# First attention: value products in plain fp32, with one copy of the transposed probabilities

**Profiler page.** The page is one execution under the profiler, slowest core; times in us unless marked ns, Lnnn a source line. Parts: engine busy times, 40 slices in busy tenths (PEclk is TensorE's granted clock), DMA queues, the critical chain, the costliest instruction groups (busy, mean ns, idle before and its releaser), DMA issues. The chain is left out here.

```text
span 2566.8 us, 38348 instructions
## 1 busy us (share of the span) xinstructions
PE 2350.3 (92%) x13466; PEld 1948.2 (76%) x13466; DVE 1532.0 (60%) x3006; ACT 1203.6 (47%) x2533; POOL 864.2 (34%) x991
## 2 busy tenths in 40 slices
PE   5589689989988987998999999999999999998999
PEld 3466356667666766886888898989898888987787
DVE  6456867766776667432566666666656566666421
ACT  1345356556665662322554554545454544544311
POOL 1022445443544440012353525353443525321000
PEclk8699899999999998999999999999999999999999
DMA  4022011101111013101001010101001010001200
GB/s 146 17 79 92 17 54 54 50 17 58 50 55 49 22 38 101 39 26 46 5 9 42 9 42 9 42 9 38 13 1 42 9 42 9 9 9 50 87 17 17
DMA packets 63682, 97.66 MB, mean 38 GB/s; under 512 B 6923, under 2 KB 35339, under 8 KB 61963
## 3 DMA queue, kind: packets, MB, share of 16 engines
q1 hardware_dynamic: 53706, 77.45, 9.3%
q10 hardware_dynamic: 9792, 17.83, 2.2%
HBM read 83.46 MB, written 15.99 MB: 39 GB/s over the span
## 5 line engine op out<-in xcount | busy, mean ns | idle before, releaser
L2189 POOL TENSOR_SCALAR a_prob<-a_prob,a_rec 128x768 f32<-128x768 f32 x256 | 232.5, 908 | 587.1 <-DVE a_rec L2459 587.1
L2353 ACT ACTIVATE a_ph<-psum 128x768 fp32r<-128x768 f32 x256 | 207.8, 812 | 430.9 <-PE psum L2230 430.9
L2464 DVE TENSOR_TENSOR a_pl<-psum,a_ph 128x768 fp32r<-128x768 f32 x256 | 245.0, 957 | 116.7 <-ACT a_ph L2353 116.3
L2453 DVE TENSOR_REDUCE a_nmax<-psum 128x1 f32<-128x768 f32 x256 | 244.3, 954 | 55.0 <-PE psum L87 53.8
L87 PE MATMUL psum<-a_ph,a_vh 128*128 128x256 f32 x768 | 234.5, 305 | 10.5 <-DVE a_ol L2470 9.6
L2346 ACT ACTIVATE a_prob<-psum,a_nmax 128x768 f32<-128x768 f32 x256 | 229.7, 897 | 17.7 <-DVE a_nmax L2453 17.5
L87 PE MATMUL psum<-a_ph,a_vl 128*128 128x256 f32 x768 | 216.8, 282 | 0.0
L87 PE MATMUL psum<-a_pl,a_vh 128*128 128x256 f32 x768 | 216.8, 282 | 0.0
L2230 PE MATMUL psum<-ident,a_prob 128*128 128x128 f32 x1536 | 211.0, 273 | 5.4 <-DVE a_pl L2464 2.8
L2230 PEld LDWEIGHTS psum<-ident,a_prob 128*128 128x128 f32 x1536 | 178.7, 140 | 22.9 <-issue 10.7
L87 PE MATMUL psum<-a_kh,a_qh 128*128 128x384 f32 x512 | 173.6, 339 | 1.4 <-DVE a_ql L2478 1.4
(11 more groups left out here) (297 smaller groups left out, 6396.4 us busy)
## 6 DMA issues: line engine op xcount, KB each, us to landing
a_raw<-in_group SPq DMA_DIRECT2D x8, 2048.0 KB, 9.7
a_raw<-in_group SPq DMA_DIRECT2D x8, 1536.0 KB, 7.6
g_wl<-dequantised SPq DMA_DIRECT2D x22, 512.0 KB, 3.6
dq_v<-in_nf ACTq DMA_DIRECT2D x35, 256.0 KB, 2.8
dequantised<-dq_turned ACTq DMA_DIRECT2D x33, 256.0 KB, 2.1
a_raw_o<-in_wo SPq DMA_DIRECT2D x16, 512.0 KB, 3.6
ix_raw<-in_idx_wq SPq DMA_DIRECT2D x16, 256.0 KB, 2.8
g_wl<-dequantised SPq DMA_DIRECT2D x44, 48.0 KB, 2.6
```

The source lines that it names most:

```text
L2189: nc.gpsimd.tensor_scalar(prob[:, v % 2, :], prob[:, v % 2, :], rec[:, v % 2:v % 2 + 1], 1.0, ALU.mult, ALU.mult).then_inc(normed, 1)
L2353: nc.scalar.activation(key_tiles(ph[:, (v // 2) % 2, :, (v % 2) * P:(v % 2 + 1) * P]), turned_banks, ACT.Copy).then_inc(pt_hi, 1)
L2453: nc.vector.tensor_reduce(nmax[:, s:s + 1], c.psum[:, 2 * s:2 * s + 2, 0:HK], mybir.AxisListType.XY, ALU.max, negate=True).then_inc(maxed, 1)
L2464: nc.vector.tensor_tensor(key_tiles(pl[:, m, :, cols]), turned_banks, f32(key_tiles(ph[:, m, :, cols])), ALU.subtract).then_inc(pt_lo, 1)
```

**Timings so far.**

| | before |
|---|---|
| median of 3 runs | 2566.42 us (2566.06 to 2567.48) |
| the profiled execution's own time | 2568.57 us |
| its span in the trace | 2566.8 us |
| granted TensorE clock, mean | 0.969 |
| busy over the span: PE / DVE / ACT / POOL | 92% / 60% / 47% / 34% |
| busy in 660 to 740 us (inside the first attention): PE / DVE / ACT / POOL | 72.10 / 54.49 / 50.11 / 36.62 us of 80 |
| granted clock in 660 to 740 us | 1.00 |

**Reference program.**

```python
scores = (einsum('bhqd,bhkd->bhqk', q_nope, k_nope) + einsum('bhqd,bhkd->bhqk', q_pe, k_pe)) * QKD ** (-0.5)
...
scores = jnp.where(mask[:, None], scores, -jnp.inf)
attn = jax.nn.softmax(scores, axis=-1)
out = jnp.einsum('bhqk,bhkd->bqhd', attn, v).reshape(b, s, H * VD)
return out @ o_w
```

**Change tried.** The split of the values (`VH`, `VL`) at the end of `latents` and the split of the transposed probabilities go. `weigh` takes the values and the probabilities as they are, by one plain fp32 product of 256 columns in place of three passes of 256 columns; the plain product of 128 columns beside it stays. ACT copies both banks of transposed probabilities with one instruction of 768 columns in place of two of 512 and 256, and DVE's subtraction is left out, so PE waits for ACT's copy (`pt_in`) where it waited for DVE's (`pt_lo`).

```diff
@@ latents, ScalarE and VectorE @@
-                act.wait_ge(v_base, TT + 1)
-                nc.scalar.activation(c.VH[:, :, :], c.V[:, :, :], ACT.Copy).then_inc(v_hi, 1)
...
-                dve.wait_ge(v_hi, 1)
-                nc.vector.tensor_tensor(c.VL[:, :, :], c.V[:, :, :], f32(c.VH[:, :, :]), ALU.subtract).then_inc(v_hi, 1)
@@ attention0 @@
-        p0h, p0l, p1 = sb("p0h", [P, 2, 2, S], F32R), sb("p0l", [P, 2, 2, S], F32R), sb("p1", [P, 2, 2, P])
+        turned_p = sb("turned_p", [P, 2, 2 * (S + P)])
+        p0 = lambda s, h: turned_p[:, s, h * S:(h + 1) * S]
+        p1 = lambda s, h: turned_p[:, s, 2 * S + h * P:2 * S + (h + 1) * P]
...
                 def weigh(g, u):
                     n, b = g * NU + u, u % B
-                    pe.wait_ge(pt_lo, n + 2)
+                    pe.wait_ge(pt_in, n + 2)
                     pe.wait_ge(o_lo, n + 2)
                     for h in range(2):
                         cols = slice(64, 192) if h == 0 else slice(0, 128)
-                        vh, vl, v = (x[:, 2 * b, cols] for x in (c.VH, c.VL, c.V))
-                        passes(pe, PO[:, 0:S], three(vh, vl, p0h[:, u % 2, h, :], p0l[:, u % 2, h, :]), start=h == 0,
-                               stop=False)
-                        last = pe.matmul(PO[:, P:S], c.V[:, 2 * b + 1, cols], p1[:, u % 2, h, :], start=False,
-                                         stop=h == 1)
+                        pe.matmul(PO[:, 0:S], c.V[:, 2 * b, cols], p0(u % 2, h), start=h == 0, stop=False)
+                        last = pe.matmul(PO[:, P:S], c.V[:, 2 * b + 1, cols], p1(u % 2, h), start=False, stop=h == 1)
                     last.then_inc(pv_done, 1)
...
@@ ScalarE, in a unit @@
-                        nc.scalar.activation(p0h[:, u % 2, :, :].rearrange("p h s -> p (h s)"), PT0, ACT.Copy
-                                             ).then_inc(pt_hi, 1)
-                        nc.scalar.activation(p1[:, u % 2, :, :].rearrange("p h s -> p (h s)"), PT1[:, 0:2 * P], ACT.Copy
-                                             ).then_inc(pt_hi, 1)
+                        nc.scalar.activation(turned_p[:, u % 2, :], c.banks(4, 2)[:, 0:2 * (S + P)], ACT.Copy
+                                             ).then_inc(pt_in, 1)
@@ VectorE, in a unit @@
-                        dve.wait_ge(pt_hi, n * 2 + 2)
-                        flat = lambda ap: ap.rearrange("p h s -> p (h s)")
-                        nc.vector.tensor_tensor(flat(p0l[:, s, :, :]), PT0, flat(f32(p0h[:, s, :, :])), ALU.subtract
-                                                ).then_inc(pt_lo, 1)
```

More of the change, by code:

```diff
@@ L962, in latents @@
         turned_part, u_ready, u_turned, u_hi, u_lo = sem("part"), sem("u"), sem("u_turned"), sem("u_hi"), sem("u_lo")
-        v_base, v_hi, iw_done, k_full = sem("v"), sem("v_hi"), sem("iw"), sem("k_full")
+        v_base, iw_done, k_full = sem("v"), sem("iw"), sem("k_full")
         KV0, KP0, IK0, IW0 = Q_RANK, Q_RANK + KV_RANK, Q_RANK + KV_RANK + ROPE, PROJ - IDX_H
@@ L1396, in attention0 @@
         recd, recd_seen, normed = sem("recd"), sem("recd_seen"), sem("normed")
-        pt_hi, pt_lo, pv_done, o_hi, o_lo = sem("pt_hi"), sem("pt_lo"), sem("pv"), sem("o_hi"), sem("o_lo")
+        pt_in, pv_done, o_hi, o_lo = sem("pt_in"), sem("pv"), sem("o_hi"), sem("o_lo")
         projected, added, w_part = sem("projected"), sem("added"), sem("w_part")
@@ L1558, in turn @@
                     pe.wait_ge(normed, n * 4 + 4)
-                    pe.wait_ge(pt_lo, n + 1)
+                    pe.wait_ge(pt_in, n + 1)
                     s = u % 2
@@ L1583, in output @@
                     if t == 0:
-                        pe.wait_ge(pt_lo, g * NU + (NU + 1))
+                        pe.wait_ge(pt_in, g * NU + (NU + 1))
                     if t == 2:
@@ L1669, in _ @@
                 act.sem_inc(exped, 8)
+                act.sem_inc(pt_in, 1)
                 act.wait_ge(tables, 32)
@@ L1783, in _ @@
                 dve.sem_inc(recd, 2)
-                dve.sem_inc(pt_lo, 1)
                 dve.sem_inc(o_lo, 2)
@@ L2588, in macaron @@
                 c.V = sb(l0, "V", [P, TT, 192])
-                c.VH, c.VL = sb(l0, "VH", [P, TT, 192], F32R), sb(l0, "VL", [P, TT, 192], F32R)
                 c.IW, c.mask = sb(l0, "IW", [P, TT, IDX_H]), sb(l0, "mask", [P, B, P + S], BF16)
```

**After the run.** Run time stayed within half a per cent, down by 0.19%.

| | before | after |
|---|---|---|
| median of 14 runs | 2566.63 us (2563.21 to 2568.62) | 2561.61 us (2559.96 to 2563.17) |
| the profiled execution's own time | 2568.57 us | 2560.45 us |
| its span in the trace | 2566.8 us | 2558.6 us |
| granted TensorE clock, mean | 0.969 | 0.971 |
| busy time PE / DVE / ACT | 2350.3 / 1532.0 / 1203.6 us | 2354.5 / 1492.2 / 1197.5 us |

The ratio after to before is 0.9981, with a 95% interval of 0.9973 to 0.9989: faster by 5 us, or by 2.8 to 6.9 us. The two profiled executions lie 8.2 us apart, more than the medians. Part of that was there before any changed instruction: PE's first matmul already starts 1.3 us earlier after, and the transposes just ahead of the change 1.1 us. So stages are compared by lengths inside one trace, not by the two spans.

The account below looks back on a forecast made before the run. PE was taken as the bound in the first attention (72 of 80 us). The sum +9 - 7 - 3 - 2.5 - 2.5, with another -1 for weigh's share at the group's end, gave about -7 us: 2559.5 us, range 2551 to 2567.

Parts of the forecast that it names:

- The longer product: In weigh of the first attention: a head takes +0.07 us, +9 us over 128 heads, where PE is never let wait.
- The end of a group: At weigh of a group's last unit: without DVE's subtraction PE goes on 0.9 us earlier, about 7 us over eight groups.
- The rival by which these waits only move to another releaser: At the groups' ends: nothing absorbed, PE pays its 9 us, only the values' split returns, about 2573 us; slower had 0.07.
- The waits inside a group: Two or three places inside a group where PE waits for ACT and DVE: a longer weigh is absorbed, 2 to 3 us.
- the copy's worth: On ACT inside a group: one copy for two shortens the chain by about 0.2 us each time, some 3 us.
- The values' split: At the end of the latents' block: its 1.76 us, with the wait for its high part 2.4 us, goes once.

**Why the prediction came out near the time.**

The time forecast was 2559.5 us, with 2551 to 2567 as the range; measured were 2561.61 us, 5 us below the 2566.63 us before. The direction held. The gain is 0.19%, so of the forecast's three outcomes it was not the likeliest (faster by over 0.2%, 0.58) but just the second (within 0.2%, 0.35). Of the four terms of the sum two held and two were mis-sized, both against the gain; the terms as measured give only 4 us, and that the time came within 2.1 us of the forecast is in part luck.

**Main cause of the outcome.** More than half of the gain that the traces show comes from outside the attention: the split of the values at the end of the latents' block stood on the path. Without it PE's wait ahead of the next block is 8.33 us instead of 10.76; with the split alone put back it was 10.76 again, while the attention's groups kept their length. The attention itself gives only about 1.4 us, since a group went from 81.72 to 81.55 us. There two large terms cancel: the longer products and the shorter waits. This is read from the traces; the times are too coarse for it, as the kernel with the split put back took 0.9987 of the kernel before (0.9977 to 0.9996) and the whole change 0.9981 (0.9973 to 0.9989).

- **The longer product.** Forecast: PE pays 0.07 us a head, 9 us, with 0.42 us for the plain product of 256 columns. Measured: that product takes 0.44 us and a head 0.66 us in place of 0.58, so 0.16 us for each of the 64 units, 10.2 us. With three passes of the high parts alone in place of the plain product, a group fell from 81.55 to 80.64 us. So PE is indeed the bound in most of the units, and the change made its work longer. The Trainium skill, in "FP8 and Floating Point Precision" (TensorE Precision Notes), states that a true fp32 product takes four passes of the array; the trace agrees in time, with 0.44 us for 256 columns at a granted clock of 1.00 (4 x 256 columns at 2.4 GHz are 0.43 us).
- **The end of a group.** Forecast: without DVE's subtraction the preparations run earlier, and the wait before the last weigh (the product of probabilities and values) shrinks by about 1 us, the longer weigh ahead of it set aside. Measured: 2.01 to 1.02 us. With the subtraction alone put back it was 1.80 us, and a group took 82.34 us in place of 81.55. So 0.78 of the 0.99 us is the subtraction's. The other 0.21 is gone with the subtraction in place too; two waits inside a group lost about as much each, by the longer weigh and the single copy. This step held. The rival by which these waits only move to another releaser, with 2573 us, did not come.
- **The waits inside a group: the step that missed.** Forecast: PE's waits for a chain over ACT and DVE absorb 2 to 3 us of the longer products, and one copy for two shortens ACT's chain by about 0.2 us each time, 3 us more; 5.5 us in sum. Measured: the wait in the middle of a group fell from 1.18 to 0.96 us and that two units before its end from 0.47 to 0.25, 0.22 us each. With the three shorter passes put in they were 1.12 and 0.41, so 0.16 to 0.17 of it is one absorbed longer weigh; with two copies in place of one they were 1.01 and 0.31, so only 0.05 to 0.06 is the shorter chain. Over eight groups and two places that is 2.6 us absorbed, but only 1 us from ACT. The absorption was right; the copy's worth was a third of the forecast. With two copies in place of one a group grew by 0.10 us, 0.8 us in all.
- **Why the copy's worth was wrong.** The forecast named no row for its 0.2 us; it is close to the difference of the durations, 0.98 us (0.60 and 0.38) against 0.81. But on ACT the next instruction starts before the one ahead has ended: the first copy's start and that of the exponential behind lie 0.75 to 0.76 us apart with two, and 0.71 with one. One instruction less is worth 0.05 us here. The Trainium skill, in "Perfetto Trace Analysis" (Optimizing Scalar/DVE Operations), states a per-instruction overhead of about 51 ns for ScalarE on PSUM, and that the profile shows about twice that, as the other half overlaps with the next instruction. The 0.05 us agrees with that; the overlap in these rows, 0.10 to 0.12 us for each copy, is larger than that half.
- **The values' split.** Forecast: 2.4 us, once. Measured: 2.43 us. This step held. Behind it the trace after has about half a microsecond less at the lower clock, which the sum did not contain and which is not shown to come from the split.

Set together by the trace: +10.2 for the products, -7.9 at the groups' ends (8 x 0.99), -3.5 inside the groups, -2.4 for the split and about -0.5 for the clock behind it: -4 us, against -7 forecast and 5 (2.8 to 6.9) measured.

What stays open: the two profiled executions are 8.2 us apart. Of the 4 us beyond this sum, 1.1 us lie ahead of the change. Another 1.5 us are one stretch of the kernel before, 789.4 to 792.8 us, that ran at a clock of 0.50 behind a wait at a group's end: the two groups that it touches took 82.72 and 82.25 us in place of 81.70 to 81.76. No such stretch stood at that end of a group after. The rest is not placed. The times too go with the clock: on the chip of the added runs, where the kernel before took 2571.31 us in the median, its 14 runs with a mean granted clock of 0.967 took 2569.3 to 2573.5 us, the 8 with 0.969 took 2566.2 to 2571.3, and the four altered kernels run there (the split, the two copies or the subtraction put back, or the three shorter passes put in) had 0.969 to 0.970 in the mean where the kernel before had 0.968. How much of the measured 5 us is the clock, and whether the change raises it, no run here separates.

**What to carry to other kernels.**

Where an engine is the bound, first read what the change does to that engine in distances of starts: fewer instructions (two records for three) were more time here, 0.66 us a head for 0.58. Then look at what stands ahead of the few instructions for which the bound engine waits: the subtraction that went was worth about 0.8 us a group at one place, where the other engine's list put it and the work behind it before a needed result, and nothing that shows at the other seven (the group's 0.79 us is that wait's 0.78). Work at the end of a block, on whose end the next block's loads hang, counted in full here: 2.43 us for both parts of the split, 0.59 us for its high part alone.

**What the runs showed of the hardware.**

After PE's long wait at the end of the latents' block the granted clock was 0.50 (1.2 GHz) in every trace and then rose to 1.00 (2.4 GHz): there matmuls of 512 columns start 0.43 us apart at first and 0.23 us apart later. The lower clock lasted some 5.0 and 4.9 us behind the wait of 10.76 us, in the kernel before and with the split put back. In the four kernels without the split's low part it lasted 3.9, 3.7, 3.8 and 3.4 us behind waits of 8.33, 8.43, 8.56 and 8.92 us. Among these four the longest wait has the shortest slow stretch, so these traces do not show that the length of the wait sets it. Between the kernel before and the changed one the difference makes about half a microsecond: they are 3.57 us apart at the first matmul behind the wait (135.84 and 132.27 us) and 4.1 us at the first product of the attention (277.1 and 273.0 us).

A stretch at 0.50 does not cost the same everywhere. In the kernel before, the one from 789.4 to 792.8 us cost 1.5 us; three others inside the attention's groups, near 414, 496 and 577 us, left their groups at 81.76, 81.70 and 81.74 us, where a group without one took 81.72.
